# A graph network on one core: VectorE builds both one-hots of each group, ScalarE only weighs, and the stream's loops are written out

## The diff under test

ACT's `hots`, four Abs and one Relu for each group, with the tile `away` and the semaphores `distant` and `hot_d_ready`, are taken out. DVE's `hots` makes the target's one-hot too, by a second comparison of the same form behind the first. The loops `Fori` over the groups, on DVE, ACT, PE and SyncE, become Python loops over all 111 groups, so indices and waits are constants, the repeated waits on `ready` go, and PE loads five or six numbers for a group's step where it loaded eight. POOL's program is the same text as before.

```diff
             def weigh_hots(g, u):
                 k = u % 2
-                eng.wait_ge(ready, 1)
                 eng.wait_ge(hots_ready, g + 1)
                 eng.wait_ge(counted, g + 1)
                 for c in range(CH):
                     a = eng.activation(hot_w[:, k, c, :], hot[:, k, 0, c, :].bitcast(F32), ACT.Copy,
-                                       scale=weight[:, bass.ds(g * CH + c, 1)])
+                                       scale=weight[:, g * CH + c:g * CH + c + 1])
                 a.then_inc(hot_w_ready, 1)
-
-            def hots(g, u):
-
-                eng.wait_ge(ready, 1)
-                eng.wait_ge(hot_d_ready, g + 1)
-                for c in range(CH):
-                    a = eng.activation(away[:, c, :], iota_n[:, :], ACT.Abs, scale=-1.0,
-                                       bias=local[:, 1, bass.ds(g * CH + c, 1)])
-                a.then_inc(distant, 1)
-                eng.wait_ge(distant, g + 1)
-                eng.wait_ge(counted, g + 1)
-                eng.activation(hot[:, u % 2, 1, :, :], away[:, :, :], ACT.Relu, scale=-1.0, bias=ones[:, 0:1])\
-                   .then_inc(hot_d_ready, 1)
...
             def hots(g, u):
-                eng.wait_ge(ready, 1)
                 eng.wait_ge(counted, g + 1)
-                eng.tensor_tensor(hot[:, u % 2, 0, :, :], iota_n[:, :].unsqueeze(1).broadcast_to([P, CH, P]),
-                                  local[:, 0, bass.ds(g * CH, CH)].unsqueeze(2).broadcast_to([P, CH, P]),
-                                  ALU.is_equal).then_inc(hots_ready, 1)
+                for t in range(2):
+                    h = eng.tensor_tensor(hot[:, u % 2, t, :, :], iota_n[:, :].unsqueeze(1).broadcast_to([P, CH, P]),
+                                          local[:, t, g * CH:(g + 1) * CH].unsqueeze(2).broadcast_to([P, CH, P]),
+                                          ALU.is_equal)
+                h.then_inc(hots_ready, 1)
...
             def accumulate(g, u):
-                found = numbers(g)
+                found = numbers(g, CH + 2)
...
-                eng.wait_ge(ready, 1)
                 eng.wait_ge(hots_ready, g + 1)
-                eng.wait_ge(hot_d_ready, g + 2)
                 eng.wait_ge(hot_w_ready, g + 1)
...
-            with eng.Fori(0, LOOPS) as j:
-                for u in range(U):
-                    body(U * j + u, u)
-            for u in range(REST):
-                body(LOOPS * U + u, u)
+            for g in range(NG):
+                body(g, g % U)
```

More of the change, by code:

```diff
@@ L646, in stream_phase @@
     U = 6
-    LOOPS = NG // U
-    REST = NG - LOOPS * U
     WIN = 36
@@ L699, in stream_phase @@
         hot_w = sb("hot_w", [P, 2, CH, P], F32)
-        away = sb("away", [P, CH, P], F32)
         prod = sb("prod", [P, CH * HID], F32)
@@ L750, in stream_phase @@
         score_ready = sem("sc_score_ready")
-        distant = sem("sc_distant")
-        hot_d_ready = sem("sc_hot_d_ready")
         hots_ready = sem("sc_hots_ready")
@@ L796, in _ @@
             eng.wait_ge(rows_out, 16)
[L797 to L803, removed]
+            for g in range(NG):
+                eng.wait_ge(turned_hots, g + 1)
+                eng.dma_start(rows[:, g % 3, :], row_tab[g * CH:(g + 1) * CH, :, :].rearrange("c t e -> (c t e)")
+                              .partition_broadcast(P)).then_inc(rows_in[g % 3], 16)
             eng.dma_start(lin_b[:, :, :], lin_tab.rearrange("h n -> (h n)").partition_broadcast(P)).then_inc(lin_in, 16)
@@ L915, in weigh_hots @@
                     a = eng.activation(hot_w[:, k, c, :], hot[:, k, 0, c, :].bitcast(F32), ACT.Copy,
-                                       scale=weight[:, bass.ds(g * CH + c, 1)])
+                                       scale=weight[:, g * CH + c:g * CH + c + 1])
                 a.then_inc(hot_w_ready, 1)
-            def hots(g, u):
-                eng.wait_ge(ready, 1)
-                eng.wait_ge(hot_d_ready, g + 1)
-                for c in range(CH):
-                    a = eng.activation(away[:, c, :], iota_n[:, :], ACT.Abs, scale=-1.0,
-                                       bias=local[:, 1, bass.ds(g * CH + c, 1)])
-                a.then_inc(distant, 1)
-                eng.wait_ge(distant, g + 1)
-                eng.wait_ge(counted, g + 1)
-                eng.activation(hot[:, u % 2, 1, :, :], away[:, :, :], ACT.Relu, scale=-1.0, bias=ones[:, 0:1])\
-                   .then_inc(hot_d_ready, 1)
             def body(g, u):
                 weigh_hots(g, u)
-                if not isinstance(g, int) or g + 1 < NG:
-                    hots(g + 1, (u + 1) % U)
-            eng.sem_inc(hot_d_ready, 1)
             eng.wait_ge(ready, 1)
-            hots(0, 0)
-            with eng.Fori(0, LOOPS) as j:
-                for u in range(U):
-                    body(U * j + u, u)
-            for u in range(REST):
-                body(LOOPS * U + u, u)
+            for g in range(NG):
+                body(g, g % U)
             def exps(n):
@@ L985, in _, with numbers @@
             mm.then_inc(rows_turned, 1)
-            def numbers(g):
+            def numbers(g, n):
                 found = nc.values_load_multi_w_load_instructions(
-                    chunk[0:1, bass.ds(g + 1, 1), :].rearrange("p a w -> p (a w)"), engines=PE_ENGINE,
+                    chunk[0:1, g + 1, 0:n], engines=PE_ENGINE,
                     min_val=0, max_val=NT - 1,
@@ L996, in gather @@
                 k = u % 2
-                found = numbers(g)
+                found = numbers(g, CH + 1)
                 here = found[CH]
-                eng.wait_ge(ready, 1)
                 eng.wait_ge(turned_hots, g + 4)
@@ L1037, in body @@
                 accumulate(g, u)
-                if not isinstance(g, int) or g + 2 < NG:
+                if g + 2 < NG:
                     gather(g + 2, (u + 2) % U)
@@ L1043, in _ @@
             eng.wait_ge(xlr_ready, 2)
+            eng.wait_ge(ready, 1)
             for g in range(2):
                 gather(g, g)
[L1046 to L1050, removed]
+            for g in range(NG):
+                body(g, g % U)
             def turns(n):
@@ L1121, in _, with turn_hots @@
             eng.sem_inc(ready, 1)
-            def turn_hots(g, u, loop):
+            def turn_hots(g, u):
                 r = u % 3
-                eng.wait_ge(ready, 1)
-                eng.wait_ge(rows_in[r], 16 * loop + 16)
+                eng.wait_ge(rows_in[r], 16 * (g // 3) + 16)
                 eng.wait_ge(gathered, 2 * g + 2)
@@ L1132, in hots @@
             def hots(g, u):
-                eng.wait_ge(ready, 1)
                 eng.wait_ge(counted, g + 1)
-                eng.tensor_tensor(hot[:, u % 2, 0, :, :], iota_n[:, :].unsqueeze(1).broadcast_to([P, CH, P]),
-                                  local[:, 0, bass.ds(g * CH, CH)].unsqueeze(2).broadcast_to([P, CH, P]),
-                                  ALU.is_equal).then_inc(hots_ready, 1)
+                for t in range(2):
[3 more added lines that the diff above has]
+                h.then_inc(hots_ready, 1)
             def flush(g):
                 found = nc.values_load_multi_w_load_instructions(
-                    chunk[0:1, bass.ds(g + 1, 1), CH:2 * CH].rearrange("p a w -> p (a w)"), engines=DVE_ENGINE,
+                    chunk[0:1, g + 1, CH:2 * CH], engines=DVE_ENGINE,
                     min_val=0, max_val=NT - 1,
@@ L1151, in flush, with body @@
                     eng.tensor_copy(wt[:, bass.ds(tile, 1), :].rearrange("p a n -> p (a n)"), acc[:, NPAD:NPAD + D])
-                eng.wait_ge(ready, 1)
                 eng.wait_ge(flush_passed, g + 2)
                 return eng.tensor_copy(cell[:, 0:1], ones[0:1, 0:1])
-            def body(g, u, three):
+            def body(g, u):
                 for h in range(2):
                     bank = (2 * u + h) % 3
-                    eng.wait_ge(ready, 1)
                     eng.wait_ge(gathered, 2 * g + h + 5)
@@ L1167, in body @@
                        .then_inc(weighed, 1)
-                if not isinstance(g, int) or g + 2 < NG:
-                    turn_hots(g + 2, (u + 2) % U, three[(u + 2) // 3])
-                eng.wait_ge(ready, 1)
+                if g + 2 < NG:
+                    turn_hots(g + 2, (u + 2) % U)
                 eng.wait_ge(weighed, 2 * g + 5)
-                eng.tensor_reduce(score[:, bass.ds(g * CH * HEADS, CH * HEADS)],
+                eng.tensor_reduce(score[:, g * CH * HEADS:(g + 1) * CH * HEADS],
                                   prod[:, :].rearrange("p (a d) -> p a d", d=HD), AX.X, ALU.add).then_inc(score_ready, 1)
                 flush(g - 1).then_inc(flush_passed, 1)
-                if not isinstance(g, int) or g + 1 < NG:
+                if g + 1 < NG:
                     hots(g + 1, (u + 1) % U)
             for g in range(2):
-                turn_hots(g, g, 0)
+                turn_hots(g, g)
             hots(0, 0)
             eng.wait_ge(pair_steps, 7)
[L1182 to L1186, removed]
```

(2 more changed lines are left out.)

## The program it belongs to

```python
src, dst = edge_index (plus one loop per node)
xl = (x @ Wl).reshape(n, H, D); xr = (x @ Wr).reshape(n, H, D)
msg = xl[src] + xr[dst]
act = where(msg > 0, msg, 0.2 * msg)
e = einsum('ehd,hd->eh', act, att)            # one score per edge and head
m = segment_max(e, dst); p = exp(e - m[dst])
alpha = p / (segment_sum(p, dst)[dst] + 1e-16)
out = segment_sum(alpha[..., None] * xl[src], dst) @ W_up
# other layers: sums over the same edges, and a 1024 x 1024 matrix scattered from
# (src, dst, edge_weight)
```

## Baseline

| what | value |
|---|---|
| time, median of 3 runs | 2434.73 us |
| the profiled execution's own time | 2432.02 us |
| its span | 2430.3 us, mean granted clock 0.964 |
| PE, DVE, ACT, POOL busy over the span | 2109.8, 1586.5, 821.5, 805.3 us |
| window 700 to 800 us, in the stream | PE 83.62, DVE 90.03, ACT 66.70, POOL 77.81 us busy |
| L1163 DVE, product with `att`, x222 | 688 ns each, idle 74.4 us before them, 72.3 of it for PE `sc_msgs` |
| L1136 DVE, source one-hot, x111 | 672 ns each |
| L924 ACT Abs x444, L929 ACT Relu x111 | 387 ns and 723 ns each |
| L894 POOL scatter, x444 | 529.6 us, idle 211.2 us before them, 119.4 of it issue |
| first instruction of the next phase in the chain of waits | 1113.60 us |

### One profiled run, no edit

The page is one execution under the profiler, slowest core; times in us unless marked ns, Lnnn a source line. Parts: engine busy times, 40 slices in busy tenths (PEclk is TensorE's granted clock), DMA queues, the critical chain, the costliest instruction groups (busy, mean ns, idle before and its releaser), DMA issues.

```text
span 2430.3 us, 35726 instructions
## 1 busy us (share of the span) xinstructions
PE 2109.8 (87%) x10895; PEld 1736.8 (71%) x10896; DVE 1586.5 (65%) x2519; ACT 821.5 (34%) x1793; POOL 805.3 (33%) x750
## 2 busy tenths in 40 slices
PE   5799967888888858874999999999999999996998
PEld 5177747777777757763888887788788778785876
DVE  7999978888888869984442375312476642454267
ACT  0065546666766643332111122000221111224321
POOL 1588853777777766772000000000000000000000
PEclk9999989999999988986999999999999999998999
DMA  1355422122122267215543355322465653322255
GB/s 52 110 167 162 125 84 69 58 56 56 58 58 58 57 218 281 108 56 182 195 164 124 129 196 189 127 99 96 177 215 210 232 191 127 138 73 81 84 183 176
DMA packets 124839, 317.04 MB, mean 130 GB/s; under 512 B 39412, under 2 KB 46031, under 8 KB 123315
## 3 DMA queue, kind: packets, MB, share of 16 engines
q1 hardware_dynamic: 89843, 260.05, 30.2%
q0 software_dynamic: 33440, 52.83, 7.4%
q10 hardware_dynamic: 1440, 2.62, 0.3%
HBM read 212.30 MB, written 102.95 MB: 130 GB/s over the span
## 4 chain that ended last, share of the span: by engine, by line
PE 45%; DVE 3%; DMA 3%; issue 2%; ACT 1%; SPq 0%; POOL 0%; DVEq 0%; POOLq 0%; ACTq 0%
PE ch_acc L1746 17%; PE ch_acc L1749 17%; PE ch_acc L1748 10%; PE ch_turn L1683 2%; DMA ch_left_in<-x 1%; DMA ch_right_in<-in_L_gnn_W_self_dram 0%; PE ch_turn L1691 0%; DVE ch_right_lo_a L1796 0%; DMA ch_right_in<-in_L_gnn_W_up_dram 0%; ACT ch_right_hi_a L1599 0%; DVE ch_bn_stat L1919 0%; DMA ch_left_in<-x3p 0%; DVE ch_y L1900 0%; DVE ch_y L1897 0%; DVE ch_y L1896 0%
## 5 line engine op out<-in xcount | busy, mean ns | idle before, releaser
L1746 PE MATMUL ch_acc<-ch_right_hi_a,ch_left_hi 128*128 128x512 f32 x1520 | 604.4, 398 | 23.4 <-issue 22.4
L894 POOL DMA_INDIRECT s_tab<-carry,st_pair_i x444 | 529.6, 1193 | 211.2 <-issue 119.4
L1749 PE MATMUL ch_acc<-ch_right_lo_a,ch_left_hi 128*128 128x512 f32 x1520 | 597.7, 393 | 0.0
L1746 PEld LDWEIGHTS ch_acc<-ch_right_hi_a,ch_left_hi 128*128 128x128 f32 x1520 | 289.1, 190 | 85.8 <-issue 25.7
L1749 PEld LDWEIGHTS ch_acc<-ch_right_lo_a,ch_left_hi 128*128 128x128 f32 x1520 | 289.0, 190 | 61.3
L1748 PE MATMUL ch_acc<-ch_right_hi_a,ch_left_lo 128*128 128x512 f32 x820 | 321.8, 392 | 0.0
L1009 PE MATMUL sc_msgs<-sc_xlr_hi,sc_hot_t 128*128 x888 | 230.0, 298 | 61.8 <-issue 47.7
L299 POOL DMA_INDIRECT edge_tab<-pr_record,pr_slot_i x160 | 203.9, 1275 | 119.2 <-issue 119.2
L1009 PEld LDWEIGHTS sc_msgs<-sc_xlr_hi,sc_hot_t 128*128 128x128 f32 x888 | 168.6, 190 | 81.1 <-issue 80.5
L1009 PE MATMUL sc_msgs<-sc_xlr_lo,sc_hot_t 128*128 x888 | 218.6, 282 | 0.0
L1163 DVE SCALAR_TENSOR_TENSOR sc_prod<-sc_msgs,sc_att_b 128x512 f32<-128x512 f32 x222 | 151.6, 688 | 74.4 <-PE sc_msgs L1009 72.3
(11 more groups left out here) (295 smaller groups left out, 3540.0 us busy)
## 6 DMA issues: line engine op xcount, KB each, us to landing
sc_rows<-row_tab SPq DMA_DIRECT2D x111, 256.0 KB, 3.2
s_tab<-pr_empty SPq DMA_DIRECT2D x10, 2560.0 KB
so_scores<-s_tab SPq DMA_DIRECT2D x10, 2560.0 KB, 12.3
x<-ch_y SPq DMA_DIRECT2D x30, 512.0 KB, 3.0
ch_left_in<-x SPq DMA_DIRECT2D x30, 512.0 KB, 4.2
ch_row_in<-x SPq DMA_DIRECT2D x30, 512.0 KB, 5.6
ch_left_n<-adj_tab SPq DMA_DIRECT2D x40, 320.0 KB, 3.6
z<-ch_y SPq DMA_DIRECT2D x20, 512.0 KB, 2.6
```

What stands on the lines that cost most here:

```text
L894: eng.indirect_dma_start(s_tab, bass.IndirectOffsetOnAxis(ap=pair_i[:, c:c + 1], axis=0), score[:, c * HEADS:(c + 1) * HEADS], None).then_ ...
L1746: eng.matmul(here, high, right_hi(n)[:, n0:n0 + 512], start=(k == 0), stop=False, skip_group_check=True)
L1749: mm = eng.matmul(here, high, right_lo(n)[:, n0:n0 + 512], start=False, stop=(k == kt - 1), skip_group_check=True)
```

## Measured

New time over old: 1.0112, so slower.

The change made the kernel slower and its times unsteady. The median went from 2434.35 to 2470.15 us (four executions, 2439.78 to 2497.34), a ratio of 1.0112 with a 95% interval of 1.0083 to 1.0141; a second set on another occasion, 2476.87 to 2522.84 us, gave 1.020 (1.016 to 1.024). The execution that was profiled is the fastest one, 2439.78 us, so its trace shows only the small part of the loss.

The account below looks back on a forecast made before the run. TensorE was taken to pace the stream and GpSimd's back-to-back scatters to set the block's end. 11 us for the second one-hot less 2 us for an earlier start gave 2434.7 + 9, about 2443 us, range 2422 to 2490.

Parts of the forecast that it names:

- the sum itself: Whole kernel: 11 us over 111 groups for the second one-hot, less 2 us for an earlier start, 2434.7 + 9.
- GpSimd sets the end, not TensorE: End of the block: next phase waits for GpSimd's last scatter, starting at 1101.33 us; TensorE paces only the stream.
- ScalarE's work is not on the path; the stream ends 10 to 20 us sooner: Stream: VectorE gains about 0.61 us a group; the 10 to 20 us are lost as the softmax part waits for scatters.
- GpSimd gets in between two operations, so the second one-hot costs it little, 0.1 us a group: Stream's scatters: GpSimd is let in as VectorE's next operation begins; second one-hot costs 11 us over 111 groups.
- If the pair holds as one block, 0.6 us a group on top, 40 to 70 us: Stream's scatters, slower case: both one-hots hold GpSimd as one block, up to 0.6 us a group more; slower overall 0.46.
- The scatters may meet VectorE's operations less often, 2420 us: Stream, faster case: changed rhythm spares scatters part of 0.15 us each; 444 come out 15 us ahead; faster overall 0.27.

Follow-up runs that it names:

- the straight programs alone: Against the changed kernel, ScalarE again makes the target's one-hot by Abs and Relu, Python loops and constant waits stay; 2430.85 us, ratio 0.9989.

## Looking back

### Why the prediction was right about the side and wrong about the way

The forecast was 2443 us with a range of 2422 to 2490, more likely slower than not. The measured medians were 2470.15 us and, in a second set, 2503.93. The first lies in the range, the second above it. That the first lies in it is owed to the room that was left for the case in which the two one-hots hold GpSimd as one; the sum itself put the loss at 9 us, and it measured 36 and 71.

**The main cause of the outcome.** GpSimd's 444 score scatters set when the block ends, and in the changed kernel they can lock into a slow rhythm with VectorE. VectorE now repeats a group every 4.25 us with hardly any idle time, and its two one-hots, back to back, hold a scatter that starts with them through both: 2.08 us in place of 0.96. With the next one held beside `hot_t` to 1.55 us, two scatters fill exactly one group, where otherwise three fit. In an execution of 2517 us this lasted from about 550 us to the end of the stream, 50 scatters in 100 us in place of 71; of those that started from 420 to 860 us, 63 of 241 took over 1.8 us (before, none of 303), and the last scatter started 88 us later than before. In an execution of 2440 us it never took hold (9 of 299), and the last scatter was 5 us later. So how long it lasts differs from execution to execution; that this makes the whole spread of one and the same program, 2440 to 2523 us, is inferred from these two traces. When the same operations were put in another order, the one-hots apart, the kernel took 2438.43 us (ratio 1.0008, 0.9988 to 1.0027).

**"GpSimd sets the end, not TensorE"** was right. A kernel with the straight programs alone ended its stream some 31 us sooner and took 2430.85 us (ratio 0.9989, 0.9975 to 1.0002): VectorE idled 36.4 us ahead of the score tiles, where before it idled 9.4. In all eight traces (two of the changed kernel, one each of the kernel before and of five variants) the rest of the kernel behind the last scatter took 1327 to 1332 us, while the last scatter moved by 95.

**"ScalarE's work is not on the path; the stream ends 10 to 20 us sooner"** was right in kind: it ended 24 us sooner in the trace of the 2440 us execution. VectorE's group was put at 4.4 us; it took 4.25 between flushes and 4.52 in the mean, before 4.72.

**"GpSimd gets in between two operations, so the second one-hot costs it little, 0.1 us a group"** is the step that failed. It was read off a scatter that was let go between two 2.5 us softmax operations of VectorE. Between these stands an accumulator read, as the trace of before shows; between the two one-hots of the changed kernel stands nothing.

```profile
1078.93 2.47 DVE L1198 CUSTOM_DVE_ANT_0 so_prob<-so_scores,st_lin_b 128x1280 f32<-128x1280 f32 x1
1081.33 0.09 DVE L1198 DVE_READ_ACCUMULATOR2_ANT so_top<- 128x1 f32 x1
```

That the accumulator read is what lets GpSimd in there is not shown. The pair of one-hots holds as one: 2.08 us for a scatter that starts with it, against 2.02 beside one merged instruction of 1.20 us; that merged kernel took 2442.94 to 2487.61 us. A small reduction between the two, which leaves 0.06 us from the end of the first to the start of the second, is not a reliable opening: up to 554 us of that trace a scatter that started with the first one-hot was held through both (29 of 29, 2.21 us), from 563 us on through the first alone (44 of 45, mostly 1.48 us), with VectorE's times the same; that kernel took 2477.59 us. The Trainium skill, "SBUF — State Buffer", section "SBUF: two separate sides", describes the interface that VectorE and GpSimd share as an exclusive lock, taken by a VectorE instruction in a 2-port mode or, against a GpSimd operation that reads SBUF, one with two SBUF inputs, and held for the whole instruction; the traces agree in that nearly every held scatter ended 0.82 to 0.85 us after the one-hot or the pair, whatever the length of the hold. That one hold runs through two back-to-back instructions is what the 2.08 us show.

**"If the pair holds as one block, 0.6 us a group on top, 40 to 70 us"** was named as the danger, and the range covered most of it. That was the right mechanism: the pair does hold as one. Its size was put as a sum over groups; it is rather a state that lasts or does not, and the last scatter came 5 us later than before in one trace and 88 in the other.

**"The scatters may meet VectorE's operations less often, 2420 us"** had something to it: with the second one-hot alone and the loops kept, six of ten executions took 2423 to 2429 us, and in the one of them that was traced the last scatter started 8 us earlier than before. Four of the ten took 2446 to 2451 us.

What stays open: in the fast rhythm of the changed kernel a scatter that starts 0.02 us behind `hot_t` is not held (0.96 us long), in the slow one a scatter just as far behind is held (1.55 us long), and with the small reduction between the one-hots the same starts were held for 2.21 us or for 1.48. What decides it is finer than the trace, and why an execution falls into the slow rhythm or leaves it is not known. Why the loops protect the kernel is argued, not shown: with them VectorE's rounds between flushes vary, mostly between 4.25 and 4.55 us, which might shake a locked pattern loose. Of the four longer executions of that kernel there is no trace.

### What to carry to other kernels

When one engine scatters back to back and another holds it up by turns, the mean loss for each operation can mislead: two engines with rounds of fixed length can fall into step, and here it was worth far more than the added work whether two or three operations fitted into a round. Keep operations of VectorE that hold GpSimd up away from each other, with a whole product or reduction between them (0.5 us and more from the end of one to the start of the next were enough here, 0.06 us were not reliably so), and look at the spread of the times and at a trace of a long execution before believing one profile, here the fastest of four. And a faster stream gains nothing while its slowest consumer ends last: here the straight programs bought 31 us of stream and no measurable time.

### What the runs showed of the hardware

- An indirect DMA of GpSimd takes 0.96 us plus 0.30 of issue when undisturbed, 1.5 when it starts with a VectorE comparison of two SBUF inputs (0.67 us), 2.08 with two of them back to back, and with a gap of 0.06 us between these 2.21 in one stretch and 1.48 in another. VectorE's products, which read PSUM and one SBUF tile, and its reductions were not seen to hold it: of the 104 scatters that started clear of the comparisons in the 2440 us execution, none took over 1.02 us.
- One program had times 83 us apart (2440 to 2523 us), with VectorE's round between flushes the same to 0.01 us in the traces of a 2440 and a 2517 us execution. They differ in where in that round GpSimd's operations start and which of them are held.
- A low mean TensorE clock can be a mere symptom: in the 2517 us execution it was 0.943, while TensorE stood still from 1100 to 1140 us at a granted 0.50 (1.2 of 2.4 GHz) waiting for scatters, and the dense part behind took no longer than before.
